# Attention and mixture of experts on eight cores: float32 maxima for chunk 0, slot-wise placing, exponentials by twos, new orders

### What does this kernel compute?

```python
q, k, v = proj(x, Wq), proj(x, Wk), proj(x, Wv)            # 16 heads x 8
q = q * cos + rotate_half(q) * sin                          # k likewise
attn = softmax(einsum('bhsd,bhtd->bhst', q, k) / 8 ** -0.5)
x1 = layernorm(x + einsum('bhst,bhtd->bhsd', attn, v).merge_heads() @ Wo.T)
scores = sigmoid(x1 @ gate_w.T); sel = top_k(scores + expert_bias, 2)
routed = sum over sel of (square(relu(bf16(x1 * score) @ w_up.T)) @ w_down.T)
shared = square(relu(x1 @ shared_w_up.T)) @ shared_w_down.T
out = layernorm(x1 + routed + shared)
```

### Which lines change?

The score operands change layout: head dimension, half and pair are now ordered so that one DMA fills one slot of all eight pairs. Ten DMAs on two queues, the issuing of which is shared by SyncE and ScalarE, fill keys and the queries of chunks 0 and 1; six more fill the rest. The products with the selection matrix are gone. For the eight steps of chunk 0 the maxima come from float32 products of the roped keys with a query that is masked to one pair. An exponential takes two banks at once, and its eight score products alternate between the halves. The eight PSUM banks are given out word by word. Many small operations move between engines, all orders are new, and the ten products on zeros at the start stay, with 9 later ones for 25.

```diff
-Q_PARTS = (0, 0, 0, 1, 1, 2)
-K_PARTS = (1, 0, 2, 1, 0, 0)
+Q_PARTS = (2, 1, 0, 0, 0, 1)
+K_PARTS = (0, 0, 0, 1, 2, 1)
+FIRST = 2 * P
+FIRST_PLACES = 10
+SPANS = ((0, SEQ), (SEQ, SEQ + FIRST), (SEQ + FIRST, KQ))
-GROUPS = ((0, 1), (1, 3), (4, 4), (8, 4), (12, 4), (16, 4), (20, 4), (24, 4), (28, 2), (30, 2))
-WARM, FILL = 10, 4
+GROUPS = ((0, 2), (2, 2), (4, 4), (8, 4), (12, 4), (16, 4), (20, 4), (24, 4), (28, 2), (30, 2))
+WARM = 10
+NEG_RING = 3
 PE_ORDER = """
-ma.0 mb.0 fl.3 vp.0 ma.1 mb.1 ma.2 mb.2 fl.3 qr.0 wc.0 ma.3 mb.3 fl.3 nt.0 qr.1
-ma.4 mb.4 fl.3 ma.5 mb.5 fl.3 nt.1 ex.0 ex.1 ma.6 mb.6 fl.3 ma.7 mb.7 fl.3 ex.2
...
-cc.2 ex.60 ex.61 ct.2 pv.14 u2.2 y0.1 ex.62 ex.63 u1.2 u0.2 y1.1 pv.15 ga.2 y0.2 su.1
-cc.3 ct.3 u1.3 ga.3 y1.2 ys.2 u2.3 u0.3 su.2 y0.3 y1.3 ys.3 su.3
+an.0@0,1 pq.0@2 kp.0@3 kp.1@0 qr.0@1 vp.0@3 mf.0@4,5 mf.1@0,1 mf.2@2,3 mf.3@4,5 mf.4@6,7 mf.5@0,1 mf.6@2,3
+mf.7@4,5 nt.0@6 wc.0@7 fl.4@6 nt.1@7 mx.8@0,1 mx.9@2,3 ex.0@6,7 ex.1@4,5 mx.10@6,7 ex.2@0,1 mx.11@4,5 pv.0@2
+nt.2@3 ex.3@0,1 mx.12@6,7 fl.3@3 mx.13@4,5 pv.1 nt.3@3 ex.4@6,7 mx.14@0,1 mx.15@4,5 ex.5@6,7 ex.6@0,1 ex.7@6,7
+mx.16@4,5 pv.2 nt.4@3 mx.17@0,1 mx.18@6,7 ex.8@4,5 pv.3 ex.9@0,1 mx.19@4,5 fl.2@3 ex.10@6,7 ex.11@2,3 mx.20@0,1
...
+ex.25@2,3 ga.0@4 u0.0@6 u0.1@7 ct.1@5 u2.0@2 u2.1@3 pv.12@5 nt.8@7 nt.9@4 ex.26@0,1 ex.27@2,3 ga.1@7 ys.0@4
+u1.0@6 cc.2@0 u1.1@4 ex.28@2,3 ex.29@6,7 ex.30@0,1 pv.13 ex.31@2,3 ga.2@4 ct.2@6 u2.2@7 pv.14 pv.15 u1.2@4
+u0.2@7 y0.0@6 y1.0@5 y0.1@4 y1.1@7 cc.3@6 ct.3@2 ga.3@3 u2.3@6 u0.3@2 u1.3@5 su.0@4 y0.2@6 y1.2@5 ys.1@3 ys.2@2
+y0.3@7 y1.3@6 su.1@2 ys.3@3 su.2@7 su.3@3
 """
 SP_ORDER = """
-nd.0 k0.0 k0.1 k0.2 nd.1 k0.3 k0.4 k0.5 k0.6 k0.7 k1.0 nd.2 k1.1 k1.2 k1.3 k1.4
+qq.4 qq.3 lp.0 qq.1 kk.1 qq.0 kk.0 kq.5 rr.3 rr.2 kk.4 rr.5 rr.1 rr.4 kk.3 nd.0 rr.0 nd.1 nd.2 nd.3 nd.4 nd.5
...
@@ sync: one slot of all pairs (keys, and queries of chunks 0 and 1)
+            def place_both(slot):
+                sp.wait_ge(preset, 2)
+                for x in range(2):
+                    sp.wait_ge(*(part0, part1, part2)[K_PARTS[slot]][x])
+                sp.dma_start(kq_op[slot:P:SLOTS, :, 0:SEQ + FIRST], parts[:, K_PARTS[slot], 0:SEQ + FIRST])\
+                  .then_inc(placed, 16)
...
@@ tensor: maxima of chunk 0 in float32
+            def first_scores(n):
+                take("mf", n)
+                pe.wait_ge(*masked[n])
+                pe.wait_ge(k_roped, 1)
+                for w, b in enumerate(BANKS["mf", n]):
+                    rows = slice(HALF * w, HALF * (w + 1))
+                    m = mm(ps[:, b, :], masked_q[rows, n, :], roped[rows, 0:SEQ], start=True, stop=True)
+                m.then_inc(max_filled, 1)
...
-            def exp_scores(e):
-                c, a, i = place(e // 2)
-                j, w, g = UNIT_PAIRS * a + i, e % 2, group_of(e // 2)
...
-                take(f"ex{w}")
-                rows = slice(HALF * w, HALF * (w + 1))
+            def exp_scores(n):
+                c, a, i = place(n)
+                j = pair_of(a, i)
+                take("ex", n)
+                pe.wait_ge(placed, 16 * FIRST_PLACES)
+                if SEQ + P * c >= SEQ + FIRST:
+                    pe.wait_ge(rest_placed, 16 * 6)
+                g = group_of(n)
+                pe.wait_ge(neg_placed[g % NEG_RING], 16 * (g // NEG_RING + 1))
                 for t in range(CHUNKS):
-                    m = mm(exp_ps[:, w, P * t:P * (t + 1)], kq_op[rows, j, P * t:P * (t + 1)],
-                           kq_op[rows, j, SEQ + P * c:SEQ + P * (c + 1)], start=True, stop=True)
+                    for w, b in enumerate(BANKS["ex", n]):
+                        rows = slice(HALF * w, HALF * (w + 1))
+                        m = mm(ps[:, b, P * t:P * (t + 1)], kq_op[rows, j, P * t:P * (t + 1)],
+                               kq_op[rows, j, SEQ + P * c:SEQ + P * (c + 1)], start=True, stop=True)
...
@@ scalar: one exponential for both heads of a pair
-                nc.scalar.activation(probs[:, q % RING, e % 4, :], exp_ps[:, e % 2, :], ACT.Exp, scale=SCALE)\
-                    .then_inc(probs_ready, 1)
+                nc.scalar.activation(probs[:, q % RING, 2 * (n % 2):2 * (n % 2) + 2, :], two_banks("ex", n), ACT.Exp,
+                                     scale=SCALE).then_inc(probs_ready, 1)
```

### What does the profiler show before the change?

How to read it: one execution, slowest core, us unless ns; L and a number is a source line. 1 busy time by engine, 2 the same in 40 slices (tenths; PEclk the granted TensorE clock), 3 DMA queues, 4 the chain that set the end, 5 groups by cost and what they waited for, 6 DMA issues and landing times.

```text
span 105.1 us, 2896 instructions; the slowest of 8 cores (102.8 to 105.1 us)
## 1 busy us (share of the span) xinstructions
PE 86.6 (82%) x1146; PEld 56.2 (54%) x1146; DVE 65.0 (62%) x126; ACT 57.5 (55%) x124; POOL 40.6 (39%) x102
## 2 busy tenths in 40 slices
PE   5995359989938999749999989999898899895650
PEld 2351017543316556427676647777576687884440
DVE  5048660498920367999999998881712036698711
ACT  3244370141746457365885896689876975263000
POOL 7790088027140001001174551036652567774120
PEclk9999965599995579999999999999999999999955
DMA  2889914720223560000000000000000000000000
GB/s 50 210 271 158 108 23 51 142 57 0 36 39 58 84 95 2 2 6 5 3 8 3 0 8 0 8 0 1 0 6 6 20 6 0 6 25 0 25 0 25
DMA packets 5144, 4.06 MB, mean 39 GB/s; under 512 B 2148, under 2 KB 4476, under 8 KB 5132
## 3 DMA queue, kind: packets, MB, share of 16 engines
q1 hardware_dynamic: 3516, 2.15, 9.9%
q0 software_dynamic: 1072, 1.48, 9.4%
q10 hardware_dynamic: 544, 0.26, 0.8%
HBM read 2.91 MB, written 0.26 MB: 30 GB/s over the span
## 4 chain that ended last, share of the span: by engine, by line
PE 67%; ACT 13%; DVE 11%; issue 4%; POOL 2%; POOLq 1%; DVEq 0%; ACTq 0%
PE aux_ps L465 16%; PE exp_ps L447 10%; PE max_ps L424 6%; PE aux_ps L404 5%; ACT probs L645 5%; DVE negmax L747 3%; PE max_ps L569 3%; ACT relu_bf L672 2%; ACT kq_op L581 2%; PE max_ps L342 2%; PE aux_ps L379 2%; PE aux_ps L556 2%; PE aux_ps L552 2%; PE aux_ps L518 2%; PE exp_ps L388 2%
## 5 line engine op out<-in xcount | busy, mean ns | idle before, releaser
L747 DVE TENSOR_REDUCE negmax<-max_ps 128x2 f32<-128x1024 f32 x32 | 37.8, 1210 | 11.8 <-PE max_ps L424 11.5
L645 ACT ACTIVATE probs<-exp_ps 128x512 f32<-128x512 f32 x64 | 35.8, 597 | 12.3 <-PE exp_ps L447 11.7
L447 PE MATMUL exp_ps<-kq_op 64*128 64x128 bf16 x256 | 17.7, 226 | 1.9 <-ACT probs L645 0.9
L465 PE MATMUL aux_ps<-probs,v_op 128*32 128x128 f32 x512 | 18.6, 290 | 0.7 <-ACT probs L645 0.6
L447 PEld LDWEIGHTS exp_ps<-kq_op 64*128 64x128 bf16 x256 | 11.1, 97 | 9.2 <-ACT probs L645 3.0
L465 PEld LDWEIGHTS aux_ps<-probs,v_op 128*32 128x32 f32 x512 | 14.0, 116 | 3.0 <-ACT probs L645 1.4
L424 PE MATMUL max_ps<-kq_op 64*128 64x512 bf16 x64 | 13.1, 412 | 2.4 <-DVE negmax L747 1.4
L969 POOL TENSOR_TENSOR hid<-relu_bf 128x512 bf16<-128x512 bf16 x9 | 9.3, 1037 | 5.0 <-ACT relu_bf L672 4.9
L919 POOL CAST negpart<-negmax 128x8 bf16<-128x8 f32 (+2 forms) x9 | 1.7, 190 | 23.5 <-DVE negmax L747 23.5
L404 PE MATMUL aux_ps<-warm 128*128 128x512 bf16 x25 | 8.1, 440 | 1.0 <-ACT kq_op L581 1.0
L424 PEld LDWEIGHTS max_ps<-kq_op 64*128 64x128 bf16 x64 | 3.5, 97 | 6.1 <-issue 3.0
(11 more groups left out here) (177 smaller groups left out, 150.6 us busy)
## 6 DMA issues: line engine op xcount, KB each, us to landing
kq_op<-parts POOLq DMA_DIRECT2D x4, 160.0 KB, 4.9
post_sb<-in_post SPq DMA_DIRECT2D x1, 524.0 KB, 4.7
kq_op<-parts_q SPq DMA_DIRECT2D x8, 64.0 KB, 2.4
xt<-in_x_t SPq DMA_DIRECT2D x1, 256.0 KB, 3.4
upm<-in_up_main POOLq DMA_DIRECT2D x1, 256.0 KB, 5.2
dnm<-in_down_main POOLq DMA_DIRECT2D x1, 256.0 KB, 6.3
kq_op<-parts_q SPq DMA_DIRECT2D x8, 32.0 KB, 2.0
out_y<-y_out SPq DMA_DIRECT2D x4, 64.0 KB, 1.6
```

Of the source, the lines that this page charges most:

```text
L447: m = mm(exp_ps[:, w, P * t:P * (t + 1)], kq_op[rows, j, P * t:P * (t + 1)], kq_op[rows, j, SEQ + P * c:SEQ + P * (c + 1)], start=True, st ...
L465: m = mm(pv_ps[rows:rows + VCOLS, P * a:P * (a + 1)], v_op[:, t, 2 * pair_of(a, i) + w, :], probs[:, q % RING, j, P * t:P * (t + 1)], star ...
L645: nc.scalar.activation(probs[:, q % RING, e % 4, :], exp_ps[:, e % 2, :], ACT.Exp, scale=SCALE)\
L747: nc.vector.tensor_reduce(negmax[:, n, :], max_ps[:, 2 * (n % 2):2 * (n % 2) + 2, :], AX.X, ALU.max, negate=True).then_inc(max_taken, 1)
```

### How fast was the old version?

| quantity | value |
|---|---|
| times of three executions | 106.72, 109.86, 110.45 us |
| median | 109.86 us |
| profiled execution: its span, on the slowest core | 105.1 us (cores: 102.8 to 105.1) |
| busy: TensorE, weight loads, VectorE, ScalarE, GpSimd | 86.6, 56.2, 65.0, 57.5, 40.6 us |
| in 50 to 60 us: TensorE, VectorE, ScalarE, GpSimd | 9.96, 9.62, 8.10, 4.87 us |
| in 60 to 70 us: the same | 9.50, 9.19, 8.02, 2.72 us |
| in 70 to 80 us: the same | 9.10, 3.44, 8.26, 5.73 us |

### What did the forecast say?

It took three stretches to set the span, with placing perhaps opening the first exponential and VectorE and TensorE nearly full in the middle: 22 + 56.5 + 17 = 95.5 us, plus 2 to 5 us, so 99 us, range 94 to 106.

### Faster or slower?

The kernel now needs 7.7% less time.

| | before | after |
|---|---|---|
| median of executions | 109.86 us | 98.72 us |
| range | 106.72 to 110.45 | 97.87 to 99.46 |
| ratio, 95% interval | | 0.9235 (0.9164 to 0.9305) |
| span of the profiled execution, slowest core | 105.1 us | 96.1 us |

What follows compares the result with a forecast made beforehand.

Steps and rivals of the forecast that it cites:

- Run-up, forecast 22 us: Stretch before the first exponential's scores: estimated to end at 22 us instead of 26.7, 4.5 us gained.
- the time of the placing: Run-up: ten transfers moving 1.18 MB, nearest row 4.9 us for 160 KB; this may open the first exponential, estimated at 22 us.
- The maxima came late too: Run-up, chunk 0: first maximum near 10 us, eight reductions of 1208 ns ending near 20 to 21 us.
- My strongest counter-case: Transfers share rings with other loads, land near 28 us; TensorE at half clock, middle stalls; about 112 us; slower given 0.08.
- Its last part: End of the counter-case, in the middle: the new pairs, holding two banks each, stall it.
- Middle, credited 4 us: First exponential's scores to last value products: 4 us less, to 56.5 us, as value products and expert work do not shrink.
- The pass of 1024 columns: ScalarE's exponentials in the middle: 1024 columns in one pass near 1.02 us, against 1.19 for two.
- The saving of 5.5 us: ScalarE in the middle: 5.5 us less over 32 exponentials taken as passes of 1024 columns.
- Packed products: Middle, TensorE: alternating the two row halves may also pack the score products, 226 ns each by the row; no gain sized.
- Tail, credited 1 us: Stretch after the last value products: 1 us less, to 17 us, though chunk 3 still runs its whole chain there.
- Sharing: Tail: work of chunk 2 spread over engines, the reason for the 1 us credited.
- The step from span to time: Whole kernel: measured times lie 2 to 5 us above the span, so 95.5 us of span gives about 99 us.

Runs made afterwards that it cites:

- late maxima: Kernel after with chunk 0's maxima taken by bfloat16 products of the placed operands, waiting for the ten placing transfers, instead of float32 products; 106.09 us.

### Why was the prediction right in its number and wrong in its parts?

The forecast was 99 us (94 to 106) and faster; measured were 98.72 us and a ratio of 0.9235 (0.9164 to 0.9305). The direction was argued for and came true; that the number fits so well is luck, as it is right through misses that cancel.

In what follows the run-up ends with the first score products for an exponential, the middle with the last value products, and the tail with the span. TensorE's mean granted clock was 0.91 to 0.95 on the cores before; on the kernel after it was 0.93 to 0.96 on some cores and 0.80 to 0.81 on others, and "at like clock" means cores at 0.90 or above.

**Main cause of the gain.** At like clock the middle fell from 61.8 us (the median of eight cores) to 47.3 to 48.1, while run-up and tail together changed by about 1 us. Most of that is the way in which the exponentials' PSUM banks are handed over. With only that put back, two banks that are each filled by four products and waited for alone, the kernel took 108.3 us instead of 98.7, and its middle 56.6 us instead of 47.3 at like clock, 9 of the 14 us. A pair of heads has eight score products, four in each row half of the array. With both banks free all eight run in 0.40 us, while four alone take 0.38 to 0.39; before, a quarter of the groups of four ran alone. So the 256 products of the middle keep TensorE busy for 12.4 us instead of 17.7. The put-back kernel read 18.1, and there TensorE also waited 5.6 us for ScalarE's passes. The other 5 us of the middle come from the rest of the new orders, among them the expert work that moved behind the last values; they were not taken apart.

The second part keeps the run-up from growing. The maxima of chunk 0 come from float32 keys, so eight reductions, 9.7 us of VectorE, run while the operands are still in transit, and the eighth is done at 23.3 us instead of 29.6. With only these maxima put back onto the placed operands the kernel took 106.1 us, its run-up was 32.4 to 34.2 us instead of 25.1 to 28.5, and its middle was what it was on cores of that clock (53.0 against 52.3 us). So this part gives an earlier start, and not a faster middle. With both put back the kernel took 112.3 us, against 109.9 for the kernel before.

**Run-up, forecast 22 us, measured 28.75 on core 7 and 26.5 in the median: wrong.** The step that failed was the time of the placing. I took the transfer row of 4.9 us for 160 KB, allowed little more for ten transfers, and left out of the sum that the loads and the placings for later queries share the same DMA engines, which were busy throughout from 14 to 26 us (share 1.01). The last one landed at 27.58 us. The maxima came late too, the first at 15.3 us instead of near 10 and the eighth at 23.3 instead of 20 to 21, but the placing ended after them. My strongest counter-case named this (landing near 28 us, TensorE at half clock meanwhile), and that much came true: the granted clock was 0.50 in 26 to 32 us. Its last part, that pairs with two banks each would stall the middle, did not: they are what shortened it. The late landing did not make the kernel slower, since eight maxima were already done by then. With the key transfers issued first, the kernel gained 0.5 us at like clock; the wait passed to a transfer of 2 KB, which took 7.06 us behind the others.

**Middle, credited 4 us, measured 14.4: its size and its cause missed.** The pass of 1024 columns was forecast at 1.02 us and took 1.023, but splitting it again cost only 1.0 us of time. The saving of 5.5 us was worked out from 597 ns for one pass, while the same row has 33.6 us for 60 passes, 0.56 us each, as they overlap at their ends. Packed products were named and are real: products of the two row halves start 27 ns apart in the mean, those of one half 55. But I looked for them in the alternating order, which was worth 0.1 us at like clock, and gave them no size; what decides is whether both banks are free at once, and three quarters of the old groups already ran so. I read TensorE's 9.1 to 9.96 busy us in 10 as work that had to be done. Moving 2.3 us of it out of the old kernel's middle made that middle only 0.8 us shorter, and the kernel took 111.1 us instead of 109.8. Part of a full row is the cost of coming in small groups, and nothing in the row says so.

**Tail, credited 1 us, measured 0.9 on seven cores and 1.6 on core 7: right.** Sharing was the reason given, and it holds: with five scalings moved back from ScalarE to VectorE the tail took 18.0 us instead of 15.4.

**From span to time: 95.5 us of span to 99.** A core at like clock takes 90.2 us in the median, not 95.5, but 24 of 40 cores ran at 0.80 to 0.81 and took 96.45. This was in no part of the forecast, and it covered the 5 us by which the span was overestimated. The step from span to time, taken as 2 to 5 us, came from setting one execution's span against the times of others; within one execution the time is the span of the slowest core plus 1.8 us.

What stays open: how much of the 9.3 us that the two banks cost at like clock belongs to orders made for more banks; what made up the other 5 us of the middle; why some cores run at 0.81 and others of the same execution do not; and how much the late maxima cost at like clock, where the only core in question took 93.3 us.

### What carries over to other kernels?

When two engines hand PSUM banks back and forth, look at how many products run per wait before trusting a busy share: a group that doubles in size for the same time (four in 0.38 us, eight in 0.40, in two row halves) frees an engine that looked full. Fixed work that the first step needs should start on whatever copy of the data is there first, even at a dearer product, while the layout that the rest needs is still in transit; here that was worth a start 7 us earlier. Split a gain by stretch and over all cores before naming its cause, as one core's run-up differed by 2 us from the median. And compare spans core by core at like clock, as the metric of a denser kernel may be the clock's and not the schedule's.

### What did the runs show of the hardware?

- A third level of TensorE's clock: besides full speed and one half, a stretch at 0.81. On core 0 of the kernel after the clock read 0.92 in 8 to 14 us and 0.81 in 14 to 20, after TensorE had gone through zero products, angles, projections and the first maxima almost without a pause, and the core was at 0.81 or 0.5 to the end. How busy TensorE was does not tell these cores from the others: on core 7, which stayed at 1.00 in both stretches, it was busy 6.00 us of each 6, on core 0 it was 5.97 and 6.00. Cores at that level took 6.25 us more (96.45 against 90.2). The kernel before, whose TensorE was busy 2.95 of the 6 us in 8 to 14 us, had 162 of 168 cores at 0.90 or above. The Trainium skill, page TensorE: Matmul & The Clock Gate, section Seeing it yourself, tells of a peak-current limit that takes a whole die to 13/16 of the clock while dense products last. The trace agrees on the level, but not on the die: cores 0 and 1 were at 0.81 with cores 2 and 3 of the same die at 0.935 and 0.944.
- The clock came back in one kernel: with the scalings on VectorE, four cores, the whole of one die, were at 0.81 for 8 to 10 us of the run-up and then, after a stretch at half clock in the pause, at full speed for nearly all of the rest.
- A transfer of 2 KB took 7.06 us when it was issued behind the placing transfers.
- Products of 64 rows in the two row halves ran side by side when both halves' products were ready: four of one half took 0.39 us, eight of both 0.40 to 0.41, in the kernel before as after. Alternating or one half after the other made no difference (12.4 and 12.6 us busy for 256), as long as both banks were free.
